# The tail of a fused block: where the selection matrix of the last pair is kept, how many loads may run ahead, and who issues eight small copies

## The chip, the cores and the metric

The kernel runs on all 8 cores of one Trainium2 chip, one program, each core with its own eighth of the batch. The metric is the device time in microseconds of the slowest core. The engines are called PE (TensorE), DVE (VectorE), ACT (ScalarE), POOL (GpSimd) and SP (SyncE, which only issues transfers here). ACT and POOL issue transfers too.

## The reference

The input x has the shape (256, 128, 32, 32). Cut to what matters:

```python
x = x + conv(_ln_c(x), P, lam, gamma, beta)      # layer norm over channels, a product along h, leaky relu, batch norm
t = _to_tokens(x)                                # (256, 1024 tokens, 128)
t = t + ffn(_ln_t(t), gate_w, gate_b, weight1, weight2)
# ffn: 64 experts, each takes the 8 tokens with the highest probability of each image
probs  = softmax(logits, axis=1)                 # over the tokens
vals, idx = top_k(probs.transpose(0, 2, 1), 8)
pooled = einsum('bked,bke->bed', gathered, topv) # one vector per image and expert
h      = gelu(pooled @ weight1 + b1)             # 128 -> 512
out    = h @ weight2 + b2                        # 512 -> 128
outputs.at[flat_idx].add(out * topv)             # back to the 8 tokens, weighted
```

The batch norm needs the mean and variance over the whole batch. Every core computes them over all 256 images and keeps the results of its own 32.

## The kernel before, in words

The first part (up to about 770 us) normalises all 256 images, multiplies them, and gathers the sums for the batch norm. It is not touched.

The second part works on the core's 32 images in 16 pairs p (`run_phase2`, `step2` of each engine). For each pair it makes a matrix m of 128 rows (64 experts times 2 images) and 1024 columns (tokens). It holds the unnormalised weight where the token is among the expert's eight and 0 elsewhere. DVE writes it with `match_replace` (L952) into one of two buffers `mm_[q % 2]`, POOL subtracts it from the exponentials in place (L1108), PE transposes it (L586), and SP stores it to the scratch tensor `m_dram` in HBM (`store_m`, L406, 0.5 MB each). m is needed twice: transposed at once, to pool the tokens, and as it is in the last part, to spread the expert results.

The third part is the expert stage. Sixteen groups g of four experts run one behind the other: `hidden(g)`, `turn(g)`, `output(g)` on PE, Gelu on ACT (L813), two copies out of PSUM on DVE (L1011, L1014). For each group SP loads 1 MB of `weight1` and 1 MB of `weight2` (`load_w1`, `load_w2`, L417 and L425), each into a ring of three. The results of a group, `res[g % 2]`, have to come into another order, from (expert, image) rows to one block per pair, `oin`. ACT does it in `store_res`. Groups 0 to 13 go to a scratch tensor in HBM (L808), from which SP brings them back with two transfers of 448 KB (L470). Groups 14 and 15 are copied inside SBUF with 8 DMAs each of 8 KB (L805). `oin` lies where `pooled` was, so these copies wait until the last `hidden` is done.

The last part takes the 16 pairs in order. ACT scales the pair's block of `oin` (L827), PE multiplies it with m of the pair (L658), DVE adds the product to the image that waits in SBUF (L1018), and ACT issues the store of each finished image, 0.5 MB (L821). SP brings m back from HBM before that (`load_m`, L459) into M_RING homes, `m4_at`. These homes are the places of the weight rings, so each load waits until the group that used the place is done: `h_ready` for a place of `weight1`, `o_ready` for one of `weight2`. With 11 homes, the loads of p = 11 to 15 wait for `f_ready`, counted by the matmuls of the last part, as their homes still hold an earlier pair.

The order of work in each queue is the order in the source. SP's queue at the end of the program is: weights of all groups, six loads of m, the two transfers of L470 after a wait for the scratch stores of the groups up to 13, five more loads of m, then the five held ones. ACT's is: Gelu of a group, `store_res` of the group before; at the end the sixteen copies, then the scaling and the stores. POOL's last instruction is a memset (L1119).

`y_of(n)` is the place of the convolution's result of image n before it is turned into `slot(n)`; `y_of(31)` is not used by any `slot`.

Of the kernel before, what the change touches and what calls it, by code (L numbers as in the profile page):

```python
# [13 lines left out]
P = 128  # L14
HW = 1024
# [3 lines left out]
E = 64  # L19
# [8 lines left out]
B = B_ALL // NCORES  # L28
NP = B // 2
EG = P // B  # L30
EGROUPS = E // EG
# [17 lines left out]
UNITS = GI * KW  # L49
LNW = GI * KW  # L50
W1_RING, W2_RING = 3, 3
M_RING = 11


SHARES_FIRST = {"P": 14, "A": 14, "D": 4}
# [32 lines left out]
def wait_for(eng, semaphore, count):  # L88

    if count > 0:  # L90
        eng.wait_ge(semaphore, count)


def metaformer_program(nc, own_x, own_tiles, rest_tiles, conv_p, lam, gamma, beta, gate_w, gate_b,
                       weight1, weight2, out):
    oe_dram = nc.dram_tensor("oe_scratch", (E, B, P), F32, kind="Internal").ap()
    m_dram = nc.dram_tensor("m_scratch", (NP, P, HW), F32, kind="Internal").ap()

    with ExitStack() as ctx:
# [3 lines left out]
        def sem(name):  # L103
            return ctx.enter_context(nc.semaphore(name))
# [31 lines left out]
        ident = sb("ident", [P, P])  # L136
# [58 lines left out]
        rows_at = cut["w"]  # L195
# [3 lines left out]
        ex = carve(HW)  # L199
        mm_at = cut["w"]  # L200
        mm_ = [carve(HW) for _ in range(2)]
# [5 lines left out]
        ex8 = carve(K8)  # L207
# [4 lines left out]
        res = [carve(P) for _ in range(2)]  # L212
# [5 lines left out]
        def y_of(n):  # L218
            return arena_g[:, n * HW:(n + 1) * HW]


        def unit(a):
            return arena_w[:, a:a + EG * HID]

        w1_at = [w_at, rows_at + HW, rows_at + 3 * HW]
        w2_at = [w_at + (i + 1) * 2 * HW for i in range(W2_RING)]
        w1 = [unit(a).rearrange("p (e h) -> p e h", e=EG) for a in w1_at]
        w2 = [unit(a).rearrange("p (e k o) -> p e k o", e=EG, k=HC) for a in w2_at]

        m4_at = [w1_at[1] + HW, w1_at[2], w1_at[2] + HW, w2_at[1], w2_at[1] + HW, w1_at[0], w1_at[0] + HW,  # L230
                 w2_at[2], w2_at[2] + HW, w2_at[0], w2_at[0] + HW]
        m4 = [arena_w[:, a:a + HW] for a in m4_at]
        hs = [arena_s[:, i * HID:(i + 1) * HID] for i in range(2)]
        ht = [arena_w[:, mm_at + HW + i * HID:mm_at + HW + (i + 1) * HID].rearrange("p (k m) -> p k m", k=HC)
# [4 lines left out]
        oin = pooled.rearrange("p e b -> p (e b)").rearrange("p (n o) -> p n o", n=NP)  # L239
# [43 lines left out]
        ht_taken = sem("ht_taken")  # L283
        res_out = [sem(f"res_out{i}") for i in range(2)]
        oin_here = sem("oin_here")
        m_out = [sem(f"m_out{i}") for i in range(2)]
        ty_ready = sem("ty_ready")
        t_ready = sem("t_ready")
# [15 lines left out]
        match_done = sem("match_done")  # L304
# [10 lines left out]
        h_ready = sem("h_ready")  # L315
        g_ready = sem("g_ready")
        o_ready = sem("o_ready")
        o_taken = sem("o_taken")
# [44 lines left out]
        def _(sp):  # L363
# [39 lines left out]

            def store_m(q):
                wait_for(sp, m_ready, q + 1)
                sp.dma_start(m_dram[q, :, :], mm_[q % 2]).then_inc(m_out[q % 2], 16)  # L406

            def load_w1(g):
                if g < 2:
# [23 lines left out]
            load_w1(0)  # L433
            load_w1(1)
            load_w2(0)
            store_m(NP - 1)
            load_w2(1)
            load_w2(2)
            load_w1(2)
# [2 lines left out]
                load_w2(g)  # L442

            def load_m(p):
                if p < 1:
                    wait_for(sp, h_ready, EGROUPS - 2)
                elif p < 3:
                    wait_for(sp, h_ready, EGROUPS - 1)
                elif p < 5:
                    wait_for(sp, o_ready, EGROUPS - 2)  # L450
                elif p < 7:
                    wait_for(sp, h_ready, EGROUPS)
                elif p < 9:
                    wait_for(sp, o_ready, EGROUPS - 1)
                elif p < M_RING:
                    wait_for(sp, o_ready, EGROUPS)
                else:
                    wait_for(sp, f_ready, 2 * (p - M_RING) + 2)
                sp.dma_start(m4[p % M_RING], m_dram[p, :, :]).then_inc(m4_here[p % M_RING], 16)  # L459

            for i in range(2):
                wait_for(sp, m_out[i], 16 * (NP // 2))
            for p in range(M_RING):
                load_m(p)
                if p == 5:
                    through = EGROUPS - 2
                    for i in range(2):
                        wait_for(sp, res_out[i], 16 * (through // 2))
                    for b in range(2):
                        sp.dma_start(oin[b * E:b * E + EG * through, :, :],  # L470
                                     oe_dram.rearrange("e (n b) o -> b e n o", b=2)[b, 0:EG * through]).then_inc(oin_here, 16)
            for p in range(M_RING, NP):
                load_m(p)
            sp.wait_ge(out_here, 16 * B)

# [1 line left out]
        def _(pe):  # L477
# [56 lines left out]
            def step2(p, first, early, mid, late, later, last_):  # L534
# [46 lines left out]
                if late:  # L581

                    wait_for(pe, m_ready, p)
                    wait_for(pe, tx_copied, 2 * p + 3 if early else 2 * NP)
                    for k in range(8):
                        last = pe.transpose(pst[:, k, :], mm_[(p - 1) % 2][:, k * P:k * P + P], ident[:, :])  # L586
                    last.then_inc(mt_ready, 1)
                if early:

# [60 lines left out]

            pe.wait_ge(o_taken, EGROUPS)
            for p in range(NP):
                wait_for(pe, m4_here[p % M_RING], 16 * (p // M_RING + 1))
                wait_for(pe, oe_done, p + 1)
                wait_for(pe, added, 2 * p - 2)
                for h in range(2):
                    for b in range(2):
                        last = pe.matmul(sum_of(2 * p + b)[:, h * 512:h * 512 + 512], oe[p % 2][b * E:b * E + E, :],  # L658
                                         m4[p % M_RING][b * E:b * E + E, h * 512:h * 512 + 512], start=True, stop=True)
                        if h == 1:  # L660
                            last.then_inc(f_ready, 1)

        @block.scalar
        def _(act):
# [132 lines left out]

            def store_res(g):
                wait_for(act, o_taken, g + 1)
                if g >= EGROUPS - 2:  # L800
                    wait_for(act, h_ready, EGROUPS)
                    for j in range(EG):
                        for b in range(2):
                            e = b * E + EG * g + j
                            act.dma_start(oin[e:e + 1, :, :],  # L805
                                          res[g % 2][B * j + b:B * j + B:2, :]).then_inc(oin_here, 16)
                    return
                act.dma_start(oe_dram.rearrange("e b o -> (e b) o")[g * P:g * P + P, :], res[g % 2]).then_inc(res_out[g % 2], 16)  # L808
# [11 lines left out]
                    wait_for(act, added, n + 1)  # L820
                    act.dma_start(out[n, :, :], slot(n)).then_inc(out_here, 16)  # L821

            act.wait_ge(oin_here, 32 + 16 * 2 * 2 * EG)
            for p in range(NP):

                wait_for(act, f_ready, 2 * (p - 1))
# [6 lines left out]
        def _(dve):  # L833
# [101 lines left out]
            def step2(p, first, early, mid, late, later, last_):  # L935
# [10 lines left out]
                if late:  # L946

                    wait_for(dve, e8_done, p)
                    wait_for(dve, mt_ready, p - 1)
                    wait_for(dve, m_out[(p - 1) % 2], 16 * ((p - 1) // 2))  # L950
                    dve.memset(small[:, 4:5], 0.0)
                    dve.match_replace(out=mm_[(p - 1) % 2], in_to_replace=ex8, in_values=ex, imm_value=0.0).then_inc(match_done, 1)  # L952
                if mid:

                    wait_for(dve, l_ready, p + 1)
# [46 lines left out]
            run_phase2(step2, -1)  # L1002

            dve.wait_ge(pt_taken, NP)
            dve.wait_ge(m_out[1], 16 * (NP // 2))
            psht = [banks(2, 1), banks(3, 1)]
            pso = [banks(4, 1)[:, 0:P], banks(5, 1)[:, 0:P]]
            for g in range(EGROUPS):
# [12 lines left out]
        def _(pool):  # L1021
# [65 lines left out]
            def step2(p, first, early, mid, late, later, last_):  # L1087
# [16 lines left out]
                if late:  # L1104

                    wait_for(pool, match_done, p)
                    here = mm_[(p - 1) % 2]
                    pool.tensor_tensor(here, ex, here, ALU.subtract).then_inc(m_ready, 1)  # L1108
                if first:
                    add(p + 2, 0)  # L1110
# [6 lines left out]
            wait_summed(pool)  # L1117
            pool.wait_ge(m_ready, NP)
            pool.memset(arena_w[E:P, rows_at:rows_at + HID + P], 0.0).then_inc(pad_done, 1)  # L1119


def build_program():
# [38 lines left out]
```

## Time and profile before

| | us |
|---|---|
| time, median of 3 runs | 1178.16 (1176.61 to 1178.75) |
| the profiled execution | 1189.52 |
| its span, slowest core (6) | 1188.0 |
| spans of the 8 cores | 1173.8 to 1188.0 |
| busy PE, DVE, ACT, POOL | 645.0, 912.8, 760.5, 734.1 |
| bytes moved by this core | 225.50 MB, mean 190 GB/s |

A span is the time from the first to the last instruction of a core. The profiled execution is one execution, longer than the median; the time outside its span is 1.5 us. The busy shares are means over parts of the program that have different limits. The times in the rows below are microseconds from the start of the span of the core named.

### The profile page before, as it was taken

To read this page: it belongs to the slowest core of one execution; us is meant where nothing else is said; L and a number is where in the kernel's file an instruction comes from. 1 tells how busy PE (TensorE), PEld (TensorE's weight loads), DVE (VectorE), ACT (ScalarE), POOL (GpSimd) and SP (SyncE) were. 2 spreads that over 40 slices of the span, in tenths; PEclk is the share of its full clock that TensorE was granted. 3 is DMA by queue.
4 is the path that set the end of the run, shared out by engine and by line. 5 is a ranking of instruction groups with operands and counts; after the bars stand their busy time and mean duration, and the time that the engine had idled before them with its cause. 6 is when DMAs were issued, how large, how long until landed. Compare 5 with 4: busy or idle time off the path is not lost.

```text
span 1188.0 us, 48958 instructions; the slowest of 8 cores (1173.8 to 1188.0 us)
## 1 busy us (share of the span) xinstructions
PE 645.0 (54%) x19593; PEld 489.9 (41%) x19593; DVE 912.8 (77%) x2084; ACT 760.5 (64%) x1560; POOL 734.1 (62%) x1745
## 2 busy tenths in 40 slices
PE   0054545555545554655544565556776775767372
PEld 0043434444434433433433444446666674434221
DVE  4788898999999999989988896658999983111084
ACT  2588888989988988977978898534554552000010
POOL 3798887998888888878878795136566552000000
PEclk9998555555555555555555555567888889797797
DMA  9975484375476366365264430055565557999999
GB/s 225 321 214 160 151 264 173 140 285 194 140 242 212 130 234 215 113 247 187 103 253 176 145 146 4 3 103 112 125 128 122 126 108 233 302 306 312 284 316 338
DMA packets 70126, 225.50 MB, mean 190 GB/s; under 512 B 4300, under 2 KB 8268, under 8 KB 69772
## 3 DMA queue, kind: packets, MB, share of 16 engines
q1 hardware_dynamic: 58156, 187.77, 47.4%
q0 software_dynamic: 4608, 16.78, 8.2%
q10 hardware_dynamic: 7136, 17.83, 4.5%
q8 instruction: 155, 2.54, 0.9%
q14 instruction: 71, 0.58, 0.2%
HBM read 196.15 MB, written 26.08 MB: 187 GB/s over the span
## 4 chain that ended last, share of the span: by engine, by line
issue 28%; PE 23%; POOL 14%; ACT 11%; DMA 10%; DVE 9%; ACTq 1%; SPq 1%; DVEq 0%; POOLq 0%
PE ps L497 17%; DMA arena_w<-weight 7%; POOL arena_g L1052 7%; ACT arena_g L719 6%; POOL arena_w L1095 3%; DMA arena_g<-rest_tiles 2%; ACT arena_w L685 2%; DVE arena_s L864 2%; PE ps L658 2%; DVE arena_g L932 1%; DVE arena_g L1018 1%; PE ps L561 1%; DVE arena_w L967 1%; PE ps L540 1%; DVE arena_s L893 1%
## 5 line engine op out<-in xcount | busy, mean ns | idle before, releaser
L497 PE MATMUL ps<-arena_g,arena_w 32*32 32x128 f32 x16384 | 376.7, 410 | 330.1 <-issue 271.7
L497 PEld LDWEIGHTS ps<-arena_g,arena_w 32*32 32x32 f32 x16384 | 290.6, 135 | 415.9 <-issue 388.8
L1052 POOL TENSOR_SCALAR arena_g<-arena_w,arena_s 128x128 f32<-128x128 f32 x538 | 236.3, 464 | 7.5 <-POOL arena_s L1044 7.5
L1052 POOL TENSOR_SCALAR arena_g<-arena_g,arena_s 128x128 f32<-128x128 f32 x538 | 237.9, 466 | 4.1 <-POOL arena_s L1044 4.1
L893 DVE BATCH_NORM_STATS2 arena_s<-arena_w 128x6 f32<-128x512 f32 x392 | 239.9, 671 | 0.2 <-issue 0.2
L685 ACT ACTIVATE arena_w<-ps 128x2048 f32<-128x2048 f32 x112 | 185.2, 1653 | 74.6 <-PE ps L497 71.8
L864 DVE BATCH_NORM_STATS2 arena_s<-arena_w 128x6 f32<-128x256 f32 x512 | 169.7, 408 | 10.5 <-DMA arena_w<-rest_tiles 10.5
L864 DVE BATCH_NORM_STATS2 arena_s<-arena_g 128x6 f32<-128x256 f32 x512 | 169.7, 408 | 8.7 <-DMA arena_g<-rest_tiles 8.5
L719 ACT ACTIVATE arena_g<-arena_w,arena_s 128x128 f32<-128x128 f32 x418 | 167.7, 485 | 7.1 <-POOL arena_s L1044 7.0
L719 ACT ACTIVATE arena_g<-arena_g,arena_s 128x128 f32<-128x128 f32 x418 | 167.8, 485 | 5.7 <-POOL arena_s L1044 5.7
L1102 POOL DMA_DIRECT2D arena_g<-own_x x31 | 27.6, 891 | 77.4 <-ACT arena_g L752 75.5
L759 ACT ACTIVATE arena_w<-ps 128x1024 f32<-128x1024 f32 x32 | 32.7, 1022 | 63.0 <-PE ps L540 63.0
L813 ACT ACTIVATE arena_s<-ps 128x512 f32<-128x512 f32 x16 | 9.6, 598 | 90.9 <-PE ps L614 90.9
L1014 DVE COPY arena_w<-ps 128x128 f32<-128x128 f32 x16 | 4.7, 292 | 80.9 <-PE ps L634 76.6
L932 DVE STREAM_TRANSPOSE arena_g<-arena_g 128x1024 f32<-128x1024 f32 x31 | 65.1, 2099 | 1.7
L872 DVE RECIPROCAL arena_s<-arena_s 128x32 f32<-128x32 f32 x64 | 22.3, 348 | 55.8 <-ACT arena_s L668 55.4
L540 PE MATMUL ps<-ident,arena_g 128*128 128x128 f32 x248 | 45.5, 345 | 28.2 <-DMA arena_g<-own_x 18.2
L752 ACT ACTIVATE arena_g<-arena_g,bn 128x1024 f32<-128x1024 f32 x31 | 38.4, 1239 | 35.0 <-DVE arena_g L932 34.4
L1095 POOL TENSOR_TENSOR arena_w<-arena_w,neg_half 128x8 f32<-128x8 f32 x32 | 52.9, 1653 | 4.7
L1034 POOL TENSOR_SCALAR arena_s<-arena_s 128x32 f32<-128x32 f32 x64 | 14.6, 228 | 65.0 <-DVE arena_s L872 61.5
L540 PEld LDWEIGHTS ps<-ident,arena_g 128*128 128x128 f32 x248 | 39.0, 183 | 30.2 <-issue 30.2
L942 DVE BATCH_NORM_STATS2 arena_w<-arena_w 128x6 f32<-128x256 f32 x128 | 44.3, 419 | 8.4 <-ACT arena_w L759 8.1
(130 smaller groups left out, 1030.6 us busy)
## 6 DMA issues: line engine op xcount, KB each, us to landing
arena_g<-rest_tiles SPq DMA_DIRECT2D x28, 2048.0 KB, 15.1
arena_w<-rest_tiles SPq DMA_DIRECT2D x27, 2048.0 KB, 9.9
arena_w<-weight SPq DMA_DIRECT2D x32, 1024.0 KB, 14.1
arena_g<-own_x POOLq DMA_DIRECT2D x31, 512.0 KB, 5.9
out<-arena_g ACTq DMA_DIRECT2D x31, 512.0 KB, 14.2
arena_w<-own_tiles SPq DMA_DIRECT2D x4, 2048.0 KB, 8.8
arena_g<-own_tiles SPq DMA_DIRECT2D x4, 2048.0 KB, 12.3
m_scratch<-arena_w SPq DMA_DIRECT2D x16, 512.0 KB, 2.6
```

The costliest lines, as they stand in the source:

```text
L497: last = pe.matmul(half[S * j:S * j + S, w * 512 + b * COLS:w * 512 + (b + 1) * COLS], pw[rows, j * QUADS + q, :], z[g % 2][rows, :, :, (4 ...
L540: last = pe.transpose(psx[b][:, k, :], slot(2 * q + b)[:, k * P:k * P + P], ident[:, :])
L685: act.activation(evicted(m)[:, :, 0:cut_at], half[:, :, 0:cut_at], ACT.Prelu, alpha=NEG_SLOPE).then_inc(v_done, 1)
L719: last = act.activation(home(n)[:, k, :, :], raw(n)[:, k, :, :], ACT.Identity, bias=ln_nmr[i][:, s:s + 1], scale=ln_r[i][:, s:s + 1])
L752: act.activation(here, here, ACT.Identity, bias=bn_b, scale=bn_a).then_inc(t_ready, 1)
L759: act.activation(x1t[q % 4, b].rearrange("p k c -> p (k c)"), psx[b], ACT.Copy).then_inc(tx_copied, 1)
L864: last = dve.bn_stats(st[:, s:s + 2, :].rearrange("p k t -> p (k t)"), raw(GI * u + b)[:, k:k + 2, :, :].rearrange("p k q j -> p q j k"))
L893: dve.bn_stats(y_st[g % 2][:, t, b, :, :].rearrange("p h t -> p (h t)"), src).then_inc(y_dve, 1)
L932: dve.transpose(slot(n).rearrange("p (s a k) -> p a k s", a=WQ, k=KW), y_of(n).rearrange("p (q a k) -> p a k q", k=KW, a=WQ)).then_inc(ty_ ...
L942: last = dve.bn_stats(st[:, k:k + 2, :].rearrange("p k t -> p (k t)"), place[:, k:k + 2, :].rearrange("p k c -> p c k"))
L1052: last = pool.tensor_scalar(home(n)[:, k, :, :], raw(n)[:, k, :, :], ln_r[i][:, s:s + 1], ln_nmr[i][:, s:s + 1], ALU.mult, ALU.add)
L1095: pool.tensor_tensor(r2[q % 3].rearrange("p (k b) -> p b k", b=2)[:, b, :], var2[:, b, :], neg_half[:, 0:8], ALU.pow).then_inc(r_ready, 1)
```

## The change

m of the last pair is written to `y_of(31)` and neither stored nor loaded. The homes for the other fifteen are thirteen: one more in the ring of `weight1`, and the place of the bias rows, which are free once the last `output` is done. The waits of `load_m` move along by one, and the transfers of L470 come after seven loads and not six. The eight copies of group 14 are issued by POOL, which waits for the same two conditions, and have a semaphore of their own.

```diff
-M_RING = 11
+M_RING = 13
+        def m_of(q):
+            return y_of(B - 1) if q == NP - 1 else mm_[q % 2]
-        m4_at = [w1_at[1] + HW, w1_at[2], w1_at[2] + HW, w2_at[1], w2_at[1] + HW, w1_at[0], w1_at[0] + HW,
-                 w2_at[2], w2_at[2] + HW, w2_at[0], w2_at[0] + HW]
+        m4_at = [w1_at[1], w1_at[1] + HW, w1_at[2], w1_at[2] + HW, w2_at[1], w2_at[1] + HW, w1_at[0], w1_at[0] + HW,
+                 w2_at[2], w2_at[2] + HW, w2_at[0], w2_at[0] + HW, rows_at]
...
             load_w2(0)
-            store_m(NP - 1)
             load_w2(1)
...
             def load_m(p):
-                if p < 1:
+                if p < 2:
                     wait_for(sp, h_ready, EGROUPS - 2)
-                elif p < 3:
+                elif p < 4:
                     wait_for(sp, h_ready, EGROUPS - 1)
-                elif p < 5:
+                elif p < 6:
                     wait_for(sp, o_ready, EGROUPS - 2)
-                elif p < 7:
+                elif p < 8:
                     wait_for(sp, h_ready, EGROUPS)
-                elif p < 9:
+                elif p < 10:
                     wait_for(sp, o_ready, EGROUPS - 1)
...
-            for i in range(2):
-                wait_for(sp, m_out[i], 16 * (NP // 2))
+            wait_for(sp, m_out[0], 16 * (NP // 2))
+            wait_for(sp, m_out[1], 16 * (NP // 2 - 1))
             for p in range(M_RING):
                 load_m(p)
-                if p == 5:
+                if p == 6:
...
-            for p in range(M_RING, NP):
+            for p in range(M_RING, NP - 1):
                 load_m(p)
...
             for p in range(NP):
-                wait_for(pe, m4_here[p % M_RING], 16 * (p // M_RING + 1))
+                m = m_of(p) if p == NP - 1 else m4[p % M_RING]
+                if p < NP - 1:
+                    wait_for(pe, m4_here[p % M_RING], 16 * (p // M_RING + 1))
...
             def store_res(g):                      # ACT
                 wait_for(act, o_taken, g + 1)
-                if g >= EGROUPS - 2:
-                    wait_for(act, h_ready, EGROUPS)
+                if g == EGROUPS - 2:
+                    return
+                if g == EGROUPS - 1:
...
-            act.wait_ge(oin_here, 32 + 16 * 2 * 2 * EG)
+            act.wait_ge(oin_here, 32 + 16 * 2 * EG)
+            act.wait_ge(oin_near, 16 * 2 * EG)
...
-            dve.wait_ge(m_out[1], 16 * (NP // 2))
+            dve.wait_ge(m_out[1], 16 * (NP // 2 - 1))
...
             pool.memset(arena_w[E:P, rows_at:rows_at + HID + P], 0.0).then_inc(pad_done, 1)
+
+            g = EGROUPS - 2
+            pool.wait_ge(o_taken, g + 1)
+            pool.wait_ge(h_ready, EGROUPS)
+            for j in range(EG):
+                for b in range(2):
+                    e = b * E + EG * g + j
+                    pool.dma_start(oin[e:e + 1, :, :],
+                                   res[g % 2][B * j + b:B * j + B:2, :]).then_inc(oin_near, 16)
```

The writers and readers of m (DVE's `match_replace`, POOL's subtraction, PE's transposes, SP's stores) take `m_of(q)` in place of `mm_[q % 2]`.

## Rows read from the trace of the kernel before

**Rows 1.** The page's slices of 29.7 us: DMA busy tenths, and GB/s.
```profile
DMA  9975484375476366365264430055565557999999
GB/s 225 321 214 160 151 264 173 140 285 194 140 242 212 130 234 215 113 247 187 103 253 176 145 146 4 3 103 112 125 128 122 126 108 233 302 306 312 284 316 338
```

**Rows 2.** Windows of core 6: busy by engine, clock, DMA share, GB/s.
```profile
1114.00:1116.00 2.00, 0.00 (x0) 0.00 (x0) 0.00 (x0) 0.00 (x0) 0.00 (x0) 0.50 1.09 196
...
1122.00:1124.00 2.00, 0.00 (x0) 0.00 (x0) 0.00 (x0) 0.00 (x0) 0.00 (x0) 0.50 1.04 370
1124.00:1126.00 2.00, 1.07 (x4) 0.62 (x6) 0.00 (x0) 0.69 (x2) 0.00 (x0) 0.50 0.97 387
1126.00:1128.00 2.00, 2.00 (x8) 1.02 (x6) 0.00 (x0) 0.00 (x0) 0.00 (x0) 0.50 0.29 117
1128.00:1130.00 2.00, 2.00 (x6) 0.73 (x4) 1.21 (x2) 0.00 (x0) 0.00 (x0) 0.52 0.03 10
1130.00:1132.00 2.00, 1.09 (x6) 0.21 (x2) 1.97 (x3) 0.32 (x1) 0.00 (x0) 1.00 0.56 106
...
1180.00:1182.00 2.00, 0.00 (x0) 0.00 (x0) 0.00 (x0) 0.00 (x0) 0.00 (x0) 0.50 1.04 356
1182.00:1184.00 2.00, 0.00 (x0) 0.00 (x0) 0.00 (x0) 0.00 (x0) 0.00 (x0) 0.50 1.00 410
...
1186.00:1188.00 2.00, 0.00 (x0) 0.00 (x0) 0.00 (x0) 0.00 (x0) 0.00 (x0) 0.50 0.13 51
```

**Rows 3.** Windows of core 7, the same columns.
```profile
1122.00:1124.00 2.00, 2.00 (x6) 0.88 (x6) 0.00 (x0) 0.00 (x0) 0.00 (x0) 0.50 0.49 197
1124.00:1126.00 2.00, 2.00 (x8) 0.79 (x6) 0.51 (x1) 0.00 (x0) 0.00 (x0) 0.54 0.05 18
1126.00:1128.00 2.00, 1.41 (x8) 0.35 (x4) 2.00 (x3) 0.00 (x0) 0.00 (x0) 1.00 0.72 229
...
1180.00:1184.00 4.00, 0.00 (x0) 0.00 (x0) 0.00 (x0) 0.00 (x0) 0.00 (x0) 0.50 0.45 155
```

**Rows 4.** Timeline of SP's issues, core 6: start, length, count of issues.
```profile
993.38 0.34 SPq L406 DMA_DIRECT2D m_scratch<-arena_w  x1
998.31 0.92 SPq L425 DMA_DIRECT2D arena_w<-weight  x2
...
1110.99 7.84 SPq L459 DMA_DIRECT2D arena_w<-m_scratch  x5
1128.80 0.32 SPq L459 DMA_DIRECT2D arena_w<-m_scratch  x1
```

**Rows 5.** The stores of results: first issue, and the time to landing of all.
```profile
1130.10 0.39 ACTq L821 DMA_DIRECT2D out<-arena_w  x1
...
DMA to landing us min/median/max: 6.0/14.2/15.5
```

**Rows 6.** Timeline ahead of the last part; the fourth row is the chain's.
```profile
1106.49 0.69 DVE L1011 COPY arena_w<-ps 128x512 f32<-128x512 f32 x1
1106.62 11.35 ACTq L805 DMA_DIRECT2D pooled<-arena_w  x16
1109.05 0.29 DVE L1014 COPY arena_w<-ps 128x128 f32<-128x128 f32 x1 [1.87 <-DMA oe_scratch<-arena_w]
1117.36 6.95 DMA pooled<-arena_w
1124.39 0.69 ACT L827 ACTIVATE arena_w<-pooled,inv 128x128 f32<-128x128 f32 x2 [19.07 <-DMA pooled<-arena_w]
```

**Rows 7.** DVE's additions: ns min/median/max, first and last start.
```profile
L1018 DVE TENSOR_TENSOR arena_g<-ps,arena_g x31: 1211/1214/1226, 1129.9 to 1171.6; 128x1024 f32<-128x1024 f32 x31
```

**Rows 8.** Windows of core 6 before the expert stage.
```profile
1000.00:1000.50 0.50, 0.21 (x1) 0.14 (x1) 0.00 (x0) 0.04 (x1) 0.00 (x0) 1.00 0.20 53
```

**Rows 9.** POOL's transfers of x: issue in ns, and us to landing.
```profile
L1102 POOL DMA_DIRECT2D arena_g<-own_x x31: 853/878/928, 772.6 to 965.9; - x31
DMA to landing us min/median/max: 5.4/5.9/7.3
```

More of the change, by code:

```diff
@@ L285, in metaformer_program @@
         oin_here = sem("oin_here")
+        oin_near = sem("oin_near")
         m_out = [sem(f"m_out{i}") for i in range(2)]
@@ L405, in store_m @@
                 wait_for(sp, m_ready, q + 1)
-                sp.dma_start(m_dram[q, :, :], mm_[q % 2]).then_inc(m_out[q % 2], 16)
+                sp.dma_start(m_dram[q, :, :], m_of(q)).then_inc(m_out[q % 2], 16)
             def load_w1(g):
@@ L585, in step2 @@
                     for k in range(8):
-                        last = pe.transpose(pst[:, k, :], mm_[(p - 1) % 2][:, k * P:k * P + P], ident[:, :])
+                        last = pe.transpose(pst[:, k, :], m_of(p - 1)[:, k * P:k * P + P], ident[:, :])
                     last.then_inc(mt_ready, 1)
@@ L658, in _ @@
                         last = pe.matmul(sum_of(2 * p + b)[:, h * 512:h * 512 + 512], oe[p % 2][b * E:b * E + E, :],
-                                         m4[p % M_RING][b * E:b * E + E, h * 512:h * 512 + 512], start=True, stop=True)
+                                         m[b * E:b * E + E, h * 512:h * 512 + 512], start=True, stop=True)
                         if h == 1:
@@ L951, in step2 @@
                     dve.memset(small[:, 4:5], 0.0)
-                    dve.match_replace(out=mm_[(p - 1) % 2], in_to_replace=ex8, in_values=ex, imm_value=0.0).then_inc(match_done, 1)
+                    dve.match_replace(out=m_of(p - 1), in_to_replace=ex8, in_values=ex, imm_value=0.0).then_inc(match_done, 1)
                 if mid:
@@ L1106, in step2 @@
                     wait_for(pool, match_done, p)
-                    here = mm_[(p - 1) % 2]
+                    here = m_of(p - 1)
                     pool.tensor_tensor(here, ex, here, ALU.subtract).then_inc(m_ready, 1)
```

## The prediction

> **What bounds the kernel now.** I read the slices first. From the start of the tail to the end the busy share of the transfer engines is a row of nines at 284 to 338 GB/s, 310 in the mean of the last six slices [rows 1], while no compute engine is near full. So in the tail bytes count, and holes in the stream of bytes. A row average of 9 hides holes, so I cut the end of core 6, the slowest, into windows [rows 2]. The share is 1.04 and 0.97 up to 1126.0, then 0.29, 0.03 and 0.56 in three windows of 2 us, and then 0.97 or more until 1186 (two windows of that stretch stand there, and the one after it with 0.13). The hole is worth 0.71 x 2 + 0.97 x 2 + 0.44 x 2 = 4.2 us. Core 7 has the same hole earlier: shares 0.49, 0.05 and 0.72, that is 1.0 + 1.9 + 0.6 = 3.5 us [rows 3].
>
> Then I asked what makes the hole. In the source eleven loads of m (0.52 MB each) may run before the last part has produced anything, and the twelfth is held until two matmul groups of that stage are done. The queue of SP shows it: the issues of m go out from 1110.99 and the next one, which is the first held load, only at 1128.80 [rows 4]. The eleven have landed by 1126.5, and the first store of a result goes out at 1130.10 [rows 5]. Between these the queues are empty.
>
> The chain of waits says why the stores start then [rows 6]: the copy of the next to last expert results out of PSUM, then 16 small DMAs issued by ACT one behind the other, 11.35 us in all, the last at 1117.36 and landed after 6.95 us; then the first scaling at 1124.39 and the first matmul of the last part. From there VectorE's 31 additions into results start between 1129.9 and 1171.6, one every 1.39 us, each of 0.524 MB: 377 GB/s, a little more than the 356 GB/s at which they leave [rows 2, 7]. VectorE is done at 1171.6 + 1.2 = 1172.8, while the bytes flow to 1186.3. Thus the last 13.5 us are backlog: the end is the bytes plus the hole, not the compute chain.
>
> **The change part by part.** All sums are against the profiled execution, 1189.52 us with a span of 1188.0, so 1.5 us lie outside the span; that execution is 11.4 us above the median of 1178.16, and I carry the difference over, not the ratio.
>
> *m of the last pair stays in SBUF.* One load of 0.524 MB leaves the saturated stretch: at 350 GB/s (32 stores and the 5 held loads, 19.4 MB, in the 55.5 us from the end of the hole at 1130.8 to 1186.3) that is 1.5 us. One store of 0.524 MB leaves the start of the expert stage; there it costs nothing: it is issued at 993.38, the next weights are issued at 998.31 because they wait for a PE result and not for the store [rows 4], and the share falls to 0.20 at 1000 on core 6, so the queue had drained by itself before those weights came [rows 8]. Without the store it drains earlier and the weights still start at the same time. Bounds: 0 to 1.5 us of gain; I take 0. If that cover went (had the weights been issued early), the gain would be the 1.5. VectorE, GpSimd and TensorE do the same work on another address; VectorE's wait before the expert stage asks for one store less, which can make nothing later: 0.
>
> *Thirteen homes.* Two more loads, 1.05 MB, may go before the hole. They follow the others in SP's queue with no new wait, so they run from 1126.5 at 370 to 387 GB/s in the windows from 1122 to 1126 [rows 2]: 2.8 us of the 4.2 are filled. The remaining loads held by results are two, not five. The home added first shifts every load one step earlier; all the weights are ahead of them in the same queue, so no weight is later. What is later is the pair of transfers that brings the stored expert results back: one more m (1.5 us) is now ahead of it. Its landing has no row of its own. In the queue 2.6 MB of m follow it and the queue ends at 1126.5; 2.6 MB at 350 to 387 GB/s is 7 us, so it is through at about 1119 to 1120, with 1 to 2 us to be signalled, against the 1124.31 of the last small copy. With 1.5 us more it lands at about 1122.5. Bound: 1125.8 if it landed together with the last copy before.
>
> *Eight of the sixteen small copies from POOL.* ACT now issues only the eight of the last group, which start when VectorE's last copy ends at 1109.34 (1109.05 + 0.29) [rows 6]. Eight at 11.35 / 16 = 0.71 us: the last is issued at 1109.4 + 7 x 0.71 = 1114.4 and lands 6.95 later at 1121.3, 3.0 us before the old 1124.31. POOL does nothing in the tail (0.00 in all windows of [rows 2]); its eight start with ACT's old ones at 1106.6. A DMA issued by POOL costs it 0.878 us, the landing of 0.5 MB takes 5.9 us [rows 9]; so last issue 1112.8, landing 1119 to 1120. No small copy from POOL under a saturated stream stands in this trace. Its bounds: the 0.39 us of an ACT issue of a large DMA below [rows 5]; above, one completing after another, 5.9 us each, which is the rival below. I take 0.88. What was on ACT's queue behind the copies is only the first scaling, so no one else gains or loses. The last part then starts at about 1122.3 (the returning transfer is the late one), 2 us earlier, and at worst 1.5 us later than before.
>
> The Trainium skill (SBUF — State Buffer, section "Summary: rules for kernel authors") advises against a DMA from GpSimd beside VectorE, since VectorE's fast copies lock out the descriptor writing, and says to use SP or ACT. Between 1106.5 and 1114 VectorE does two copies, of 0.69 and 0.29 us, and then nothing [rows 6]. By that rule the last issue of POOL would be up to 1.0 us later, still ahead of ACT's; the sum would be unchanged.
>
> *Together.* The queue now ends at 1126.5 + 2.8 = 1129.3. Bytes of results started to flow at 1131 on average of the ramp; 2 us earlier is 1129, and any start 1.4 us earlier closes the hole. So all 4.2 us of it go, and the 1.5 us of the load: 5.7. Starting earlier than that brings nothing more, as the backlog at the end (13.5 us) stays long: 13.5 - 5.7 + 2 is still about 10 us, above the 6.0 us which a store takes in an empty queue [rows 5].
>
> One thing is taken off. The two cores of a pair are not independent: core 6 moves 352 and 356 GB/s up to 1182 and 410 from 1182 to 1184, and core 7's stream ends at 1181.8 (0.45 of the window from 1180) [rows 2, 3]; and in core 7's hole core 6 moved 370 and 387. So I take it that they share something, and that a core runs some 10% faster while its neighbour is idle. Core 6 used core 7's hole of 3.5 us that way; filled, it loses 3.5 x 0.1 = 0.4 us. Sum: 5.3 us. For core 7, 3.5 + 1.5 - 0.4 = 4.6 from 1183.8, still below core 6.
>
> The Trainium skill (HBM Reference, "Specifications (TRN2)") has this as two cores sharing 716 GB/s, about 358 each, with some 425 for one alone; this trace agrees, with 352 to 356 beside a busy neighbour and 410 beside an idle one.
>
> Profiled: 1189.5 - 5.3 = 1184.2. Median: 1178.16 - 5.3 = 1172.9 us.
>
> **Rivals.** *The returning transfer takes the place of the copies (11%).* If it landed just before 1124.3 until now, one more m ahead makes the start 1125.8. The hole is then 1.4 + 1.5 = 2.9 us: gain 5.3 - 2.9 = 2.4, 1175.8 us. For it: it has no landing row, and the window from 1114 runs at 196 GB/s [rows 2], so its small packets are slow. Against it: 370 GB/s from 1122 on is the rate of m's large packets, so it was through by then.
>
> *POOL's copies decide (4%, slower than before).* If eight of them take longer than the stream hides, the start S of the last part is theirs. The end moves by S - 1123.0 against the 5.3 gained, so it breaks even at S = 1128.3. At 4 us apart the last would be issued at 1106.6 + 28 = 1134.6 and land at 1141.5: 18.5 - 5.3 = 13.2 us slower, 1191.4. Against it: 0.878 us per issue on rows of larger transfers, VectorE nearly idle; for it only that nothing like it is in the trace.
>
> *The hole doesn't matter (7%).* Filled, it only takes from the neighbour what it gave before, and the m load is all there is: gain 1.5 - 0.4 = 1.1, 1177.1 us. Against it: the neighbour used only 10% of the hole.
>
> *More is gained (10%).* The store at the beginning counts after all (1.5 us), because the median execution has no drained queue there: 1178.16 - 6.8 = 1171.4 us.
>
> **How the numbers follow.** Forecast 68%, own range 1171.7 to 1174.2. The range of 8 in 10 is 1170.6 to 1176.2: it holds the first rival and the last and leaves out the two that undo the change. What a measurement here can tell is 0.2%, 2.4 us, so faster is below 1175.8. Faster: 68 + 10 + about half of the first rival's 11 = 84%. Same: the rest of that and the third rival, 12%. Slower: 4%.
>
> **What would show it.** In the changed kernel's windows the three shares of 0.29, 0.03 and 0.56 should be gone, with no window below 0.9 between 1105 and the end. SP's thirteenth load should be issued by 1120 without waiting; the first scaling should start near 1122.3, and its releaser should be the returning transfer or ACT's copies, not POOL's. VectorE should end near 1170.8 and the stream near 1181. The expert stage should start and end where it did. The prediction is wrong if a hole stays, if POOL's copies land behind ACT's, or if the rate in the final stretch falls under 350 GB/s so that the filled hole is paid back.

## The result and the profile after

The changed kernel takes 1171.99 us (median of 8, 1170.45 to 1175.89), the kernel before 1178.45 (median of 8, 1176.61 to 1181.23). The medians are 6.5 us apart. The ratio, with its 95% interval the figure used here, is 0.9955 (0.9942 to 0.9968): 5.3 us less, 3.8 to 6.8. Forecast were 1172.9 and 5.3 us less. The profiled execution took 1171.71 us with a span of 1170.1 on core 5, so it is an ordinary one; the profiled execution before was 11 us above its median.

The page of the changed kernel, its span and the slices that answer to [rows 1] (29.3 us each):

```profile
span 1170.1 us, 48954 instructions; the slowest of 8 cores (1161.9 to 1170.1 us)
...
DMA  9956475376466456455264440056556655999999
GB/s 224 333 195 208 140 279 194 127 264 218 136 231 218 169 197 219 141 224 199 97 258 176 147 148 4 3 88 129 111 127 124 130 111 173 298 319 318 291 358 347
```

The last two slices are at 358 and 347 GB/s, against 316 and 338. The windows of core 5, the slowest, show what became of the hole; they answer to [rows 2], with the same columns (busy by engine, clock, DMA share, GB/s):

```profile
1112.00:1114.00 2.00, 0.00 (x0) 0.00 (x0) 0.00 (x0) 0.17 (x1) 0.00 (x0) 0.50 1.02 370
1114.00:1116.00 2.00, 1.62 (x4) 0.90 (x6) 0.00 (x0) 0.53 (x2) 0.00 (x0) 0.50 1.02 404
1116.00:1118.00 2.00, 2.00 (x8) 0.91 (x6) 0.11 (x1) 0.00 (x0) 0.00 (x0) 0.67 0.98 389
1118.00:1120.00 2.00, 1.52 (x8) 0.41 (x4) 2.00 (x2) 0.00 (x0) 0.00 (x0) 1.00 0.89 287
1120.00:1122.00 2.00, 0.57 (x4) 0.40 (x6) 2.00 (x3) 0.40 (x1) 0.00 (x0) 1.00 0.98 336
...
1150.00:1160.00 10.00, 7.31 (x32) 2.64 (x28) 8.25 (x8) 1.21 (x3) 0.00 (x0) 1.00 1.03 353
...
1164.00:1166.00 2.00, 0.00 (x0) 0.00 (x0) 0.00 (x0) 0.00 (x0) 0.00 (x0) 0.77 1.03 422
1166.00:1168.00 2.00, 0.00 (x0) 0.00 (x0) 0.00 (x0) 0.00 (x0) 0.00 (x0) 0.50 0.97 395
1168.00:1170.00 2.00, 0.00 (x0) 0.00 (x0) 0.00 (x0) 0.00 (x0) 0.00 (x0) 0.50 0.21 86
```

Where the kernel before had shares of 0.29, 0.03 and 0.56, the lowest is now 0.89: the hole is filled on this core. It is not on all. On core 6, the one of [rows 2], these are the same columns around its first store at 1116.8:

```profile
1113.00:1115.00 2.00, 2.00 (x6) 0.73 (x4) 0.00 (x0) 0.00 (x0) 0.00 (x0) 0.50 0.91 367
1115.00:1117.00 2.00, 2.00 (x10) 0.78 (x6) 1.51 (x2) 0.00 (x0) 0.00 (x0) 0.82 0.48 135
1117.00:1119.00 2.00, 0.34 (x2) 0.01 (x1) 2.00 (x3) 0.40 (x1) 0.00 (x0) 1.00 0.88 299
```

Ahead of the filled hole of core 5 stand the issues, as in [rows 4] and [rows 6]. This is the timeline of core 5, with the eight copies of POOL, the returning transfers, VectorE's last copy, the eight copies of ACT, the loads of m, the first scaling and the first store, in that order:

```profile
1096.31 3.98 POOL L1135 DMA_DIRECT2D pooled<-arena_w  x8 [111.39 <-DVE arena_w L1022]
1098.89 1.85 SPq L474 DMA_DIRECT2D pooled<-oe_scratch  x2
1098.91 0.29 DVE L1022 COPY arena_w<-ps 128x128 f32<-128x128 f32 x1 [2.58 <-DMA oe_scratch<-arena_w]
1099.29 5.20 ACTq L812 DMA_DIRECT2D pooled<-arena_w  x8
1100.86 19.08 SPq L463 DMA_DIRECT2D arena_w<-m_scratch  x8
1113.83 0.69 ACT L835 ACTIVATE arena_w<-pooled,inv 128x128 f32<-128x128 f32 x2 [19.36 <-DMA pooled<-arena_w]
...
1119.20 0.39 ACTq L828 DMA_DIRECT2D out<-arena_w  x1
```

The view by source line has POOL's eight DMAs (length in ns: shortest, median, longest) and their time to landing:

```profile
L1135 POOL DMA_DIRECT2D pooled<-arena_w x8: 484/484/628, 1096.3 to 1099.8; - x8
...
DMA to landing us min/median/max: 5.4/5.5/6.7
```

POOL's last copy is issued at 1099.8 and landed by 1106.5. ACT's last is issued some 5 us after 1099.29. The first scaling comes only at 1113.83, and the view names small copies as its releaser. That is a guess of the view where several transfers share a semaphore. With a semaphore of their own (c1 and c3) the returning transfers are the releaser on 11 of 16 cores.

To compare executions whose first 980 us differ by chance, I cut the tail at four points of each core: POOL's memset (M), the first small copy (N), the first scaling (S), the first store of a result (F), and the end of the span (E). The table has means over the eight cores in us. "Hole" is the idle time of the transfer engines from ACT's first small copy to F, summed as 1 minus the share over windows of 0.5 us, a window above 1 counting as none. Over the 12 us ahead of N, where the stream is full, the same count gives some 0.5 us, so the last half microsecond of each figure is scatter of the count. "After DVE" is from VectorE's last addition to E.

| kernel | M to N | N to S | M to S | F to E | after DVE | hole | M to E |
|---|---|---|---|---|---|---|---|
| before, first profile | 112.9 | 17.5 | 130.4 | 57.1 | 14.1 | 4.2 | 193.2 |
| before, second profile (b1) | 111.5 | 18.1 | 129.5 | 57.3 | 14.3 | 4.2 | 192.5 |
| changed, first profile | 110.7 | 17.2 | 127.9 | 51.8 | 8.8 | 1.3 | 185.3 |
| changed, second profile (a4) | 111.8 | 16.2 | 128.0 | 52.2 | 9.3 | 0.5 | 185.9 |
| changed, third profile (c1) | 110.4 | 16.6 | 127.0 | 51.7 | 8.7 | 1.0 | 184.4 |
| a1 m stays | 110.4 | 17.9 | 128.3 | 54.9 | 11.5 | 3.8 | 188.8 |
| a2 homes | 111.5 | 18.4 | 129.9 | 54.1 | 10.7 | 1.4 | 189.6 |
| a3 POOL | 111.8 | 15.3 | 127.1 | 56.1 | 13.2 | 2.8 | 189.0 |
| b2 store put back | 112.6 | 17.0 | 129.6 | 51.7 | 8.6 | 1.2 | 187.0 |
| b3 return by POOL | 111.8 | 19.8 | 131.7 | 51.8 | 8.8 | 3.5 | 189.2 |
| b4 two early loads out | 111.9 | 16.3 | 128.1 | 51.6 | 7.3 | 3.1 | 185.4 |
| c2 return early | 110.4 | 14.7 | 125.1 | 53.9 | 11.2 | 1.5 | 184.6 |
| c3 two held loads out | 111.1 | 16.7 | 127.7 | 49.1 | 6.6 | 1.2 | 182.4 |
| c4 both | 110.1 | 14.5 | 124.6 | 50.7 | 8.0 | 1.1 | 180.9 |

From S to VectorE's last addition it is 48.1 to 49.1 us in all but b4 (50.0), so the compute chain of the last part did not change. The profiles of one kernel differ by up to 1.5 us in M to E, so differences of 1 us and less are not read from one row. The runs a and b were made on one chip and the runs c on another; for the first two profiles the chip is not on record. Nearly all that the edits touch, the store apart, comes behind N, so a difference from N to E says more than one from M to E.

The profiles are one execution each. The mean span of the eight cores over all executions of a run, against that of the kernel before on the same chip and in the same round, is a second measure: it is shorter by 2.7 us in a1, 3.0 in a2, 1.8 in a3 and 6.2 in a4; by 5.2 in b2, 3.1 in b3 and 6.5 in b4; by 5.6 in c1, 6.6 in c2, 8.0 in c3 and 8.5 in c4. By the scatter of the executions each is good to 1 us or a little more (95%). It is called the mean span below.

### The profile page after: what moved, and what is told of

It is laid out like the page before. It is cut to its first block, busy times and chain, and to the rows that moved or that the text cites. A ratio compares the mean times of both kernels' runs of the same rounds, so it can differ in the third digit from the quotient of the medians.

```text
span 1170.1 us, 48954 instructions; the slowest of 8 cores (1161.9 to 1170.1 us)
## 1 busy us (share of the span) xinstructions
PE 643.3 (55%) x19593; PEld 487.0 (42%) x19593; DVE 913.6 (78%) x2084; ACT 760.5 (65%) x1560; POOL 738.4 (63%) x1753
## 4 chain that ended last, share of the span: by engine, by line
issue 29%; PE 29%; DMA 10%; POOL 10%; ACT 9%; DVE 9%; ACTq 1%; SPq 1%; DVEq 0%; POOLq 0%
PE ps L501 22%; DMA arena_w<-weight 5%; ACT arena_g L725 5%; POOL arena_g L1060 4%; POOL arena_w L1103 3%; DMA arena_g<-rest_tiles 2%; DVE arena_s L872 2%; PE ps L664 2%; DVE arena_g L940 2%; ACT arena_w L691 1%; DVE arena_s L901 1%; PE ps L565 1%; PE ps L544 1%; DVE arena_w L975 1%; PE ps L615 1%
## 5 line engine op out<-in xcount | busy, mean ns | idle before, releaser
L691 ACT ACTIVATE arena_w<-ps 128x2048 f32<-128x2048 f32 x112 | 185.3, 1654 | 65.2 <-PE ps L501 59.1
L1135 POOL DMA_DIRECT2D pooled<-arena_w x8 | 4.0, 505 | 111.4 <-DVE arena_w L1022 111.4
L544 PE MATMUL ps<-ident,arena_g 128*128 128x128 f32 x248 | 45.6, 345 | 30.0 <-DMA arena_g<-own_x 17.2
## 6 DMA issues: line engine op xcount, KB each, us to landing
arena_g<-rest_tiles SPq DMA_DIRECT2D x28, 2048.0 KB, 15.3
```

The lines of the kernel that those rows point to most:

```text
L544: last = pe.transpose(psx[b][:, k, :], slot(2 * q + b)[:, k * P:k * P + P], ident[:, :])
L691: act.activation(evicted(m)[:, :, 0:cut_at], half[:, :, 0:cut_at], ACT.Prelu, alpha=NEG_SLOPE).then_inc(v_done, 1)
```

## The experiments

Two theories were set against each other. Theory A, that of the prediction: the end is set by the bytes and by the holes in their stream. Rival B: once the hole is closed, the end is the start of the last part plus the compute chain plus a landing.

**a1, m stays.** Only this part on the kernel before:

```diff
-            store_m(NP - 1)
-            for p in range(M_RING, NP):
+            for p in range(M_RING, NP - 1):
                 load_m(p)
```

> The kernel before with only the first part: m of the last pair stays in SBUF, neither stored nor loaded; eleven homes, all sixteen copies on ACT. Theory A (the end is bytes plus holes): one load less in the saturated stream, 1.5 us less; if the store counts too, up to 3.0. The hole ahead of the first result stays, some 4 us. Rival B (the end is the start of the last part plus a chain of 48.3 us plus a landing of 6 us): the start does not move, so 0 to 1.0 us less.

Ratio 0.9983 (0.9964 to 1.0002), 2.0 us less. From the first store to the end 54.9 us against 57.2, and the hole stays (3.8). That is A: a load less, in a stream that otherwise looks the same. The 2.3 us there and the 2.7 of the mean span are more than the 1.5 priced for one load and more than the 1.0 that B allowed.

**a2, homes.** `M_RING = 13` with the two added homes and the shifted waits, nothing else.

> The kernel before with only the thirteen homes; m of the last pair is stored and loaded, all sixteen copies on ACT. Theory A: two more loads fill 2.8 us of the hole, less what the start of the last part comes later through the load now ahead of the returning transfer (0 to 1.5 us): 1.3 to 2.8 us less. Rival B: the end follows the start, so 0 to 1.5 us slower.

Ratio 0.9992 (0.9976 to 1.0007), 0.9 us less, not told from none. The hole falls from 4.2 to 1.4, the 2.8 us of two loads, and 54.1 us remain from the first store on. N to S is 18.4 us against 17.5 and 18.1: the load that stands ahead of the returning transfers costs part of a microsecond at most. The mean span, 3.0 us shorter, resolves what the time does not: what is filled of the hole comes off the end, and B, which had this kernel at 0 to 1.5 us slower, misses.

**a3, POOL.** The eight copies of group 14 by POOL, nothing else.

> The kernel before with only the eight copies of group 14 issued by POOL. If ACT's sixteen copies ended the wait before: the last part starts 3.0 us earlier and the hole is 3 us shorter, 3 us less. If the returning transfer of the stored expert results ended it, or was just behind: it starts at most 1.2 us earlier, 0 to 1.2 us less. If POOL's copies are slow: slower.

Ratio 0.9981 (0.9961 to 1.0001), 2.2 us less. N to S is 15.3 us, 2.5 less, and the hole is shorter by 1.4. POOL's copies are not slow. Of the cases expected, the start lies near the first (3.0 us earlier, where the copies ended the wait) and not within the 1.2 us of the second.

**a4, all three again**, on the same chip as a1 to a3.

> The changed kernel again, beside its parts on the same chip: 5.3 to 6.5 us less than before. Theory A: the sum of the three parts alone is near this (1.5 to 2.5, 1.3 to 2.8 and 0 to 3). From the end of the second part (POOL's memset) to the end of the span some 185 us, against 193 in the profile of before.

Ratio 0.9961 (0.9945 to 0.9978), 4.6 us less; the three alone give 2.0 + 0.9 + 2.2 = 5.1, each good to about 2 us. The first two are bytes moved out of the last part, the third an earlier start into the same hole, so the last two should overlap. The other measures point that way: from N to E the three alone save 2.2 + 2.5 + 3.5 = 8.2 us against 6.4 for all (the mean of three profiles), in the mean span 2.7 + 3.0 + 1.8 = 7.5 against 6.2.

**b1, the kernel before a second time.**

> The kernel before, profiled a second time. From POOL's memset to the end of the span the first profile has 193.2 us in the mean of the cores, and the three kernels with one part each 188.8 to 189.6. If the parts are worth what their times say (1 to 2 us each), this profile has 190.5 to 191.5 and the first was a long one; if 193 again, the profile shows more gain in the tail than the times do. The idle time of the transfer engines ahead of the first result should be 4 to 5 us again.

M to E is 192.5 us, near the first 193.2 and not the 190.5 to 191.5 expected. So the tail of the profiles shortens by 7.6 us (192.8 to 185.2, the mean of three), the times by 4.6 to 5.8. The tails of a1 to a3 too are shorter by 3 to 4 us and their times by 1 to 2. The profile before is not a long one by chance alone. The mean spans, 5.6 to 6.2 us shorter for the changed kernel and 1.8 to 3.0 for a1 to a3, lie between tails and times. What makes the rest of the difference was not found.

**b2, the store put back.**

```diff
             load_w2(0)
+            store_m(NP - 1)
             load_w2(1)
```

> The changed kernel with the store of the last pair's m put back where it was (its load stays out). If the store costs nothing, as the queue drains by itself ahead of the weights: the time of the changed kernel. If it shares in the weights' stream: up to 1.5 us more, and the expert stage (memset to last copies) that much longer.

Ratio 0.9952 (0.9933 to 0.9971), no difference from the changed kernel in time. In the profiles M to N is 112.6, and it is 111.5 to 112.9 in the five profiles of kernels with this store (mean 112.1) and 110.1 to 111.9 in the nine without it (mean 111.0). That is 1.1 us, but four of the nine are runs c, made on the other chip, and none of the five is. Among the runs a and b alone it is 111.9 against 111.5. The mean span of b2 (5.2 us shorter) does not differ from that of the changed kernel (5.6 to 6.2) by more than its error either. So a cost of the store of 0 to 1.1 us is open, and none is shown.

**b3, the returning transfers by POOL.**

```diff
+            for b in range(2):
+                pool.dma_start(oin[b * E:b * E + EG * through, :, :],
+                               oe_dram.rearrange("e (n b) o -> b e n o", b=2)[b, 0:EG * through]).then_inc(oin_back, 16)
```

> The changed kernel with the two transfers that bring the stored expert results back issued by POOL behind its eight copies, so that they don't stand behind seven loads of m in SP's queue. If they end the wait ahead of the last part, it starts 3 to 5 us earlier; if the small copies do, it stays. Theory A (bytes without holes): the end then moves by at most the 1 to 2 us of hole that is left. Rival B (start plus chain): the end moves by as much as the start.

Ratio 0.9971 (0.9951 to 0.9991), by the ratios 1 to 2.4 us more than the changed kernel, with overlapping intervals. The expectation missed: the start came later, not 3 to 5 us earlier. The two issues are gone from SP's queue. The rows of core 1 say why: the row of the two transfers, who waited for them, and their landing.

```profile
L1136 POOL DMA_DIRECT2D pooled<-oe_scratch x2: 867/897/927, 1093.1 to 1094.0; - x2
...
  ACT arena_w L830: 21.5, 1
...
DMA to landing us min/median/max: 10.8/12.5/14.3
```

They are issued behind POOL's eight copies, 4.0 us after its first; in the changed kernel SP issued them between 2.5 us before and 2.6 us after that copy (cores 7 and 5), 0.2 us after in the mean. In a queue without loads of m the second still takes 14.2 to 15.5 us to land on the eight cores. Leaving SP's queue did not help, and the issue 3.8 us later goes with a start 4.1 us later (M to S 131.7 against 127.6) and a hole of 3.5 us. The end moved by 4.0. Here A and B agree again, since with a hole the stores wait for the start.

**b4, two early loads out.**

```diff
             for p in range(M_RING):
-                load_m(p)
+                if p not in (11, 12):
+                    load_m(p)
```

> The changed kernel without the loads of m for pairs 11 and 12, which use the m of pair 10: 1.05 MB less, the same work on all engines. Theory A: 1.05 MB at 355 GB/s, 2.9 us less than the changed kernel, or less where the landing of the last store (6 us) takes over. Rival B: no difference.

M to E is 185.4 us, as in the changed kernel (185.2). That speaks for B at first sight, but the two loads are those that fill the hole, so the experiment cannot tell A from B. The windows of core 2 show it open again:

```profile
1110.00:1112.00 2.00, 2.00 (x7) 0.77 (x5) 0.00 (x0) 0.00 (x0) 0.00 (x0) 0.50 0.84 340
1112.00:1114.00 2.00, 2.00 (x12) 0.95 (x8) 1.10 (x1) 0.00 (x0) 0.00 (x0) 0.89 0.06 18
1114.00:1116.00 2.00, 0.53 (x4) 0.00 (x0) 2.00 (x3) 0.21 (x1) 0.00 (x0) 1.00 0.88 270
```

The hole is 3.1 us against 0.9 in the mean of three, so 2.2 us of bytes became 2.2 us of idle time. Bytes that fill a hole are free, which A says too. The 2.9 us that the expectation had for A counted these bytes as if they lay behind the first store. The compute chain was also 1.3 us longer here than in the changed kernel, for a reason not looked into. The time has a ratio of 0.9933 (0.9913 to 0.9954), lower than that of the changed kernel (0.9951 to 0.9961); the tails do not show where that comes from, and the mean span (6.5 us shorter, against 6.2 in a4) does not show the difference.

**c1, a semaphore for the returning transfers alone.**

```diff
+            act.wait_ge(oin_back, 32)
-            act.wait_ge(oin_here, 32 + 16 * 2 * EG)
+            act.wait_ge(oin_here, 16 * 2 * EG)
```

> The changed kernel with a semaphore of its own for the two returning transfers, so that their landing has a row; order and work are the same. The time of the changed kernel (0.9952 to 0.9961 of before). If the returning transfers end the wait ahead of the last part, they land at the first scaling, 10 us or more after their issue, and ACT's eight copies land before; if the small copies end it, the other way round.

Ratio 0.9951 (0.9933 to 0.9968), the changed kernel's. Core 1, by source line: the returning transfers, ACT's copies with their landing, and the scaling with what it waited for:

```profile
L475 SPq DMA_DIRECT2D pooled<-oe_scratch x2: 971/1107/1243, 1093.8 to 1094.8; - x2
...
L813 ACTq DMA_DIRECT2D pooled<-arena_w x8: 595/596/787, 1098.5 to 1103.1; - x8
...
DMA to landing us min/median/max: 6.0/7.1/8.2
...
L837 ACT ACTIVATE arena_w<-pooled,inv x16: 385/401/402, 1112.5 to 1156.1; 128x128 f32<-128x128 f32 x16
...
  DMA pooled<-oe_scratch: 19.1, 1
```

ACT's last copy is issued at 1103.1 and landed by 1111.3 at the latest; the scaling starts at 1112.5 and waits for the returning transfers, 17.7 us after the second was issued. It is so on seven of the eight cores, with 12.1 to 17.7 us from the second issue to the scaling, and the small copies are there 0.9 to 3.0 us before the scaling. On core 4 the small copies are the last. c3, whose order up to the first scaling is the same, has it so on four cores of eight only. So two waits end close together, the returning transfers more often the later.

**c2, the return behind three loads instead of seven**, with the same semaphore.

```diff
-                if p == 6:
+                if p == 2:
                     through = EGROUPS - 2
+                    wait_for(sp, h_ready, EGROUPS)
```

The added wait is needed because `oin` lies where the last `hidden` still reads. It also holds back the loads behind the transfers that could go earlier.

> As the one before, but the returning transfers stand behind three loads of m in SP's queue and not seven. If they end the wait, the last part starts 2.5 to 3 us earlier, as far as the small copies let it. Theory A (result bytes leave in a stream that is full from the first store on; an earlier start gains until the loads and stores overlap): the 1 to 2 us of hole left, so about 1.6 us less, and the time from VectorE's last addition to the end of the span grows from 9 to 10 us. Rival B (start plus chain plus landing): all of the 2.5 to 3 us, and that time stays at 9 us.

Now the small copies are the last on all eight cores. On core 1:

```profile
L814 ACTq DMA_DIRECT2D pooled<-arena_w x8: 595/596/793, 1087.4 to 1092.1; - x8
...
DMA to landing us min/median/max: 4.1/7.0/7.4
...
L838 ACT ACTIVATE arena_w<-pooled,inv x16: 385/401/402, 1099.8 to 1142.9; 128x128 f32<-128x128 f32 x16
...
  DMA pooled<-arena_w: 17.3, 1
```

The start is 2.5 us earlier (M to S 125.1 against 127.6). The end is not: M to E 184.6 against 185.2, ratio 0.9943 (0.9925 to 0.9962) against 0.9951 (0.9933 to 0.9968) on the same chip. Against c1 itself the start is 1.9 us earlier and M to E 0.2 us longer. What was gained at the start stands after VectorE's last addition, 11.2 us instead of 8.9. B expected the end to follow and misses. A has the direction, but its 1.6 us of gain did not come either: the hole it was to come from is not shorter (1.5 against 0.9), and the mean span (6.6 us shorter against 5.6 in c1) cannot tell 1 us from none.

**c3, the two held loads out.**

```diff
-            for p in range(M_RING, NP - 1):
-                load_m(p)
```

> The changed kernel with its own semaphore for the returning transfers and without the two held loads, those of pairs 13 and 14, which use the m of pair 12: 1.05 MB less within the last part. Theory A: 1.05 MB at 355 GB/s, so up to 2.9 us less, until the landing in a nearly empty queue (6 us from VectorE's last addition) is reached. Rival B: no difference.

M to E 182.4 us, 2.8 less than 185.2 (2.0 less than c1; from N on 2.7 less than c1); ratio 0.9931 (0.9908 to 0.9954), the mean span 2.4 us shorter than in c1. VectorE's row by source line on core 1, whose span is 1163.2 us:

```profile
L1026 DVE TENSOR_TENSOR arena_g<-ps,arena_g x31: 1214/1216/1227, 1113.8 to 1155.2; 128x1024 f32<-128x1024 f32 x31
```

The windows of the same core:

```profile
1156.00:1158.00 2.00, 0.00 (x0) 0.00 (x0) 0.43 (x1) 0.00 (x0) 0.00 (x0) 0.62 1.03 358
1158.00:1160.00 2.00, 0.00 (x0) 0.00 (x0) 0.00 (x0) 0.00 (x0) 0.00 (x0) 0.50 1.02 352
1160.00:1162.00 2.00, 0.00 (x0) 0.00 (x0) 0.00 (x0) 0.00 (x0) 0.00 (x0) 0.50 0.60 207
```

The stream ends at about 1161.2, 4.8 us after VectorE (1155.2 + 1.2). So 1.05 MB that lie within the last part cost some 2.8 us, which is 375 GB/s. B had no difference.

**c4, both.**

> Both together: returning transfers behind three loads of m, and the two held loads left out. Theory A: 1.6 + 2.9 = 4.5 us less than the changed kernel. Rival B: 2.5 to 3 us less, as with the early return alone.

M to E 180.9 us, 4.3 less than the changed kernel; ratio 0.9930 (0.9911 to 0.9950), no better in time than c3. By A 4.5 was expected of the tail, by B 2.5 to 3. Of the 4.3 us, 0.9 lie ahead of N, and c2 against c1 shows that the early return does not move N (110.4 us from M in both): from N to E it is 70.8 us, against 74.2 in the changed kernel and 71.3 in c3. So from N on c4 gains 3.4 us, and the start, 2.2 us earlier from N to S than in c3, is worth 0.5 of them. That is less than A had for it (1.6) and far less than B (2.5 to 3): nearly all of the gain is the bytes. No version with the full computation is faster than the changed kernel beyond its interval; c2 comes nearest.

## Why the prediction was right, and where it was off

**The bound.** Right. The stores leave at 353 GB/s to the end and the compute chain waits for nothing new. c2 and c3 tell A from B: an earlier start alone does not move the end, fewer bytes within the last part do. The backlog behind VectorE's last addition was forecast at about 10 us and is 8.9.

**The hole.** Right in kind, a little too large in size. Forecast was 4.2 us to 0. Measured is 4.2 to 0.9 in the mean of three profiles, of which some 0.5 is scatter of the count; in the first profile it closes on core 5, and 2.4 and 2.1 us stay on cores 3 and 6. Worth 3.3 us instead of 4.2.

**The load of the last pair.** 1.5 us forecast. c3 gives 2.8 us for two loads of the same size, so 1.4. a1, with the load and the store gone, has 2.3 from the first store on.

**The store of the last pair.** 0 was forecast. The profiles have 0 to 1.1 us between kernels with and without it, 1.1 over all and 0.4 among those of one chip (b2), and the times show none. The argument was that the queue drains by itself [rows 8]; it does, but it doesn't prove that what lies before the drained moment costs nothing. The rival of 10% had 1.5 us for it; that is not borne out, and a smaller cost is open.

**The start of the last part.** Forecast 2 us earlier, measured 1.1 (N to S, 17.8 to 16.7). Named as the late one was the returning transfer, and it is so on 7 of 8 cores in c1 and 4 of 8 in c3. Its landing was put too early by some 1 us: 15.7 us from N to S were forecast (1106.6 to 1122.3) and 16.7 measured. It was taken from the bytes behind it in the queue, while c1 has 12.1 to 17.7 us from issue to use. In a2 N to S grows by 0.6 us where the first rival had 1.5, but the hole was filled all the same, so the rival's price was not paid.

**POOL's copies.** Bound by 0.39 and 5.9 us each, taken at 0.88; they are 0.484 us each and land in 5.5 us in the full stream. Over all runs they land after 5.9 us in the median, 8.9 at most. The slower rival breaks even at a start of 1128.3, which needs some 2.1 us each (1106.6 + 7 x 2.1 + 6.9). The Trainium skill (SBUF — State Buffer, section "Summary: rules for kernel authors") warns of such DMAs beside VectorE's fast copies; here only the copy of 0.29 us at 1098.91 falls within their 3.98 us, and the eight take 0.484 to 0.628 us each. That copy reads PSUM, and so do the two that the prediction counted for the rule; no run here put a longer copy, or one within SBUF, beside POOL's.

**The neighbour.** That a core runs faster beside an idle one is borne out. Core 5 goes from 353 to 422 GB/s at its end, like core 6 before [rows 2]; core 4, whose span is 1164.3 us, is then done. In the eleven profiles of kernels with the full computation there are 43 pairs of neighbours whose streams end more than 2.5 us apart, if their spans are taken to start together: the later core moves 354 GB/s in the mean up to the end of the earlier one, and 400 (360 to 420) after it. What a filled hole costs the neighbour was not tested by itself, so the 0.4 us taken off stays an estimate.

**The sum.** 5.3 us forecast and 5.3 measured (3.8 to 6.8). The terms as measured give 3.3 + 1.4 - 0.4 = 4.3, and up to 5.4 with the most that the profiles allow for the store. All of this lies within the interval, so that forecast and measured agree to the tenth is luck: the hole was over-sized by 0.9 us, and what makes up for it is not shown. The mean span shortens by 5.6 to 6.2 us and the tails of the profiles by 7.6; what lies between stays open.

## What to carry to other kernels

A row of nines for the transfer engines can hide a hole of 4 us, which was worth its length here: cut the end into windows, find which wait starts the stores, and let as many loads as there is room for run ahead of it. Bytes that fill a hole are free and bytes behind the first store cost their full time, so move loads ahead before making the compute chain start earlier; when the stream is full, an earlier start turns into backlog at the end, as c2 shows. When an edit can only act from one point on, compare from that point: in c4 0.9 us of the apparent gain lay ahead of it. Where several transfers raise one semaphore, give each its own before believing which one ended the wait.

## What the runs showed of the hardware

A small copy of 8 KB issued by POOL takes it 0.484 us in the median, one issued by ACT 0.61 us (0.53 to 1.7). Ahead of the last part they land after 5.9 us in the median if POOL issued them (1.7 to 8.9) and after 7.0 if ACT did (4.1 to 9.6, where it can be told). Two transfers of 448 KB in rows of 512 bytes came in 14.2 to 15.5 us after the second issue in POOL's queue behind small copies (b3), and 12.1 to 17.7 us after it behind seven loads in SP's queue (c1): a separate queue was no short cut past the traffic of the others. A core whose neighbour is done moves 400 GB/s in the mean against 354 before.
